# Attention's output and shift transposes move from TensorE and ScalarE to VectorE, and two kinds of PSUM banks trade places at every head

**Profiler page.** One profiled execution on the slowest core, in us unless ns is written; L12 is line 12 of the kernel. 1 busy time (PEld: TensorE's weight loads), 2 busy tenths in 40 slices (PEclk: granted clock), 3 DMA queues, 4 the chain that ended last, 5 costly groups with the idle time before them and its releaser, 6 DMA issues. The chain is left out here.

```text
span 2006.8 us, 47862 instructions
## 1 busy us (share of the span) xinstructions
PE 1951.3 (97%) x16384; PEld 1036.7 (52%) x16384; DVE 1626.5 (81%) x2075; ACT 1374.2 (68%) x2471; POOL 346.9 (17%) x379
## 2 busy tenths in 40 slices
PE   7999999999999999999999999999998799999997
PEld 3543333333333333333333333333687689999997
DVE  6799999999999999999999999994255565555564
ACT  3358888888888888888888888889544422233332
POOL 1361010001000100001000100010024532232233
PEclk9999999999999999999999999999999899999999
DMA  7954355335643454336534554341123677788884
GB/s 266 245 111 92 78 102 115 74 74 97 108 90 74 90 99 106 74 80 102 113 74 74 100 105 90 74 93 54 42 74 131 242 235 227 245 269 297 263 272 113
DMA packets 105849, 264.09 MB, mean 132 GB/s; under 512 B 20896, under 2 KB 52768, under 8 KB 99104
## 3 DMA queue, kind: packets, MB, share of 16 engines
q1 hardware_dynamic: 92624, 245.29, 48.6%
q0 software_dynamic: 13152, 17.83, 4.6%
HBM read 206.95 MB, written 73.94 MB: 140 GB/s over the span
## 5 line engine op out<-in xcount | busy, mean ns | idle before, releaser
L626 DVE TENSOR_REDUCE part_max<-psum 128x1 f32<-128x1024 f32 x1024 | 1240.8, 1222 | 50.6 <-PE psum L750 37.7
L681 ACT ACTIVATE probs<-psum 128x512 f32<-128x512 f32 x2048 | 1111.1, 596 | 145.4 <-PE psum L763 78.2
L763 PE MATMUL psum<-score_q,score_k 50*128 50x512 f32 x2048 | 745.9, 446 | 0.1
L750 PE MATMUL psum<-max_k,max_q 48*128 48x512 f32 x2048 | 737.9, 449 | 0.5 <-DVE part_max L626 0.4
L775 PE MATMUL psum<-probs,v_ones 128*32 128x256 f32 x8192 | 654.1, 391 | 9.4 <-ACT heads_sb L696 9.0
L763 PEld LDWEIGHTS psum<-score_q,score_k 50*128 50x128 f32 x2048 | 306.9, 184 | 404.7 <-ACT probs L681 390.7
L775 PEld LDWEIGHTS psum<-probs,v_ones 128*32 128x32 f32 x8192 | 162.1, 107 | 380.8 <-issue 198.1
L750 PEld LDWEIGHTS psum<-max_k,max_q 48*128 48x128 f32 x2048 | 294.2, 185 | 12.8 <-issue 7.0
L1184 ACT ACTIVATE x_sb<-psum,x_sb 128x512 f32<-128x512 f32 (+1 forms) x160 | 101.6, 636 | 257.8 <-PE psum L1564 243.1
L1583 PE MATMUL psum<-w,h_hi 128*128 128x256 f32 x1120 | 202.1, 279 | 2.7 <-DVE h_lo L1385 2.5
L1583 PEld LDWEIGHTS psum<-w,h_hi 128*128 128x128 f32 x1120 | 178.7, 189 | 13.8 <-DVE h_lo L1385 3.2
(11 more groups left out here) (185 smaller groups left out, 1352.3 us busy)
## 6 DMA issues: line engine op xcount, KB each, us to landing
w<-w_split SPq DMA_DIRECT2D x40, 2048.0 KB, 7.9
max_q<-qk_pieces SPq DMA_DIRECT2D x192, 128.0 KB, 7.2
score_k<-qk_pieces SPq DMA_DIRECT2D x192, 128.0 KB, 4.7
xs<-in_pads SPq DMA_DIRECT2D x33, 528.0 KB, 8.3
qk_pieces<-pieces SPq DMA_DIRECT2D x32, 512.0 KB, 4.6
w_split<-w_pair SPq DMA_DIRECT2D x32, 512.0 KB, 8.8
max_k<-qk_pieces SPq DMA_DIRECT2D x192, 64.0 KB, 8.2
score_q<-qk_pieces SPq DMA_DIRECT2D x192, 64.0 KB, 2.2
```

Source lines behind the costliest of these rows:

```text
L626: nc.vector.tensor_reduce(part_max[:, t, p:p + 1], ps_m[p].rearrange("q b f -> q (b f)"), axis=AXIS.X, op=ALU.max).then_inc(m_read, 1)
L681: nc.scalar.activation(probs[kb % 2][:, chunk * BLOCK:(chunk + 1) * BLOCK], bank_of(at), ACT.Exp, scale=float(HD) ** -0.5).then_inc(exp_do ...
L750: last = nc.tensor.matmul(ps_m[p][:, h, :], max_q[u][rows, t * P:(t + 1) * P], max_k[u][rows, p * BLOCK:(p + 1) * BLOCK], start=True, stop ...
L763: nc.tensor.matmul(bank_of(at), score_k[u][rows, kb * P:(kb + 1) * P], score_q[u][rows, part * BLOCK:(part + 1) * BLOCK], start=True, stop ...
```

**Timings so far.**

| | us |
|---|---|
| median of 3 runs | 1991.43 (1991.3 to 1991.99) |
| the profiled execution, span | 2006.8 |
| TensorE busy in it | 1951.3 (97%) |
| VectorE busy | 1626.5 (81%) |
| ScalarE busy | 1374.2 (68%) |
| GpSimd busy | 346.9 (17%) |

**Task.**

```python
x = x + attn(layernorm(x))          # x: 2 x 2048 tokens x 256, 16 heads of 16 dims
x = x + ffn(layernorm(x))           # 4 experts, the best 2 of each token
# attn, for each of the 2 x 16 heads:
scores = Q @ K.T / sqrt(16)         # 2048 x 2048
A = softmax(scores, axis=-1)
out = (0.6 * A + 0.4 * L) @ V       # L: a fixed band of 7 diagonals
# then out @ Wo.T + bo
```

**Patch.**

* `heads_sb` is turned by one VectorE transpose of 128x512, which works in blocks of 32x32 (`turn_heads`, after the two reductions of `kb` 1). It writes `heads_tok` directly; TensorE's four transposes and ScalarE's copy go.
* For blocks of 32x32 to be enough, the queries of a chunk must be those of one partition quadrant. So Q is projected with its tokens in the order quadrant, tile, row (the moving operand of the Q matmuls has three free dimensions), and the stores of Q write runs of 128 floats in place of 512.
* `shift` gets a layout by halves and is turned by four VectorE transposes of 32x32, one a partition quadrant, into `shift_row` (`turn_shift`, after the two reductions of `kb` 12). TensorE's transpose and ScalarE's copy go, and two DMAs carry what four did.
* The output bank is bank 2 in even heads and bank 3 in odd ones, and the ring takes the other one. So the next head's first `values` no longer waits for `copy_o`; its third score of `kb` 1 does, and the second score of `kb` 1 waits for the exponential two units back in place of three.

```diff
-                            dst = dram["qk_pieces"][qk, head:head + HEADS // KD, :, :, ds((n % BPS) * BLOCK, BLOCK)]
...
+                            if qk == 0:
+                                dst = rows.rearrange("p c (j n) -> p c j n", j=BPS)[:, :, :, ds((n % BPS) * P, P)]
+                                src = src.rearrange("p c (j n) -> p c j n", j=BPS)
...
+                            if qk == 0:
+                                rows = rows.rearrange("p (b j r) -> p j b r", b=BT, j=BPS)
...
+    TURN_AT, INVERT_AT = 1, 2
+
+    FIRST_RING, RING_OF, OUT_OF = ((0, 1, 2), (1, 0, 3)), ((1, 0, 3), (0, 1, 2)), (2, 3)
...
+    def score_bank(u, kb, c):
+        at = CH * kb + c
+        return psum[:, FIRST_RING[u][at % RING] if at < CH else RING_OF[u][(at - CH) % RING], :]
...
             for h in range(ROW_TILES):
-                for c in range(PIECES):
-                    row, first = h * ROW_TILE + STACK + c, c * ST + h * ST // ROW_TILES
-                    sp.dma_start(score_q[u][row:row + 1, :].bitcast(F32).rearrange("o (t q) -> o t q", q=P),
-                                 shift_row[first:first + ST // ROW_TILES, :].bitcast(F32)).then_inc(shift_in[u], 16)
+                row = h * ROW_TILE + STACK
+                sp.dma_start(score_q[u][row:row + PIECES, :].bitcast(F32).rearrange("c (t q) -> c t q", q=P),
+                             shift_row[h * n:(h + 1) * n, :]).then_inc(shift_in[u], 16)
...
-                    sp.wait_ge(exp_done, count_of(shift_unit(n)))
+                    sp.wait_ge(shift_turned, n + 2)
...
+        def turn_shift(m):
+            dve.wait_ge(shift_ready, m + 1)
+            rows = shift[:].rearrange("p h c t -> p (h c t)").bitcast(F32)
+            for q in range(0, P, QUAD):
+                last = nc.vector.transpose(shift_row[:, q:q + QUAD], rows[q:q + QUAD, :])
+            last.then_inc(shift_turned, 1)
+
+        def turn_heads(n):
+            dve.wait_ge(o_copied, n + 1)
+            if not isinstance(n, int) or n > 0:
+                dve.wait_ge(tok_used, n)
+            nc.vector.transpose(heads_tok[:].rearrange("p t e -> p (t e)"), heads_sb[:]).then_inc(heads_turned, 1)
...
+                    if kb == TURN_AT:
+                        turn_heads(n)
+                    if kb == INVERT_AT:
                         invert(n)
...
+                    if kb == SHIFT_AT and not (last and u):
+                        dve.wait_ge(shift_in[u], 16 * SHIFT_DMAS * (i + 1))
+                        turn_shift(n + 1)
...
+        def copy_o(n, u):
+            act.wait_ge(heads_turned, n + 1)
             act.wait_ge(pv_done, ST * (n + 1) + PV_OPEN)
-            nc.scalar.activation(heads_sb[:], ps_o, ACT.Copy).then_inc(o_copied, 1)
+            nc.scalar.activation(heads_sb[:], out_bank(u), ACT.Copy).then_inc(o_copied, 1)
...
+        def scores(n, kb, u, c):
+            if kb == 1 and c == RING - 1:
+
+                pe.wait_ge(o_copied, n + 1)
+            else:
+
+                held = 2 if kb == 1 and c == 1 else RING
+                if not isinstance(n, int) or s_done(n, kb, c) > held:
+                    pe.wait_ge(exp_done, s_done(n, kb, c) - held)
...
-                if kb == 0:
-                    pe.wait_ge(o_copied, n + 1)
...
-                    if kb == HEADS_AT:
-                        wait_bank(heads_unit(n))
-                        pe.wait_ge(o_copied, n + 1)
-                        transpose_heads(bank_of(heads_unit(n))).then_inc(s_ready, 1)
-                    if kb == SHIFT_AT and not ends:
-                        wait_bank(shift_unit(n))
-                        wait_apart(pe, count, shift_ready, n + 2, ones_set, POOL_SET)
-                        transpose_shift(bank_of(shift_unit(n))[0:PIECES * ST, 0:P]).then_inc(s_ready, 1)
```

More of the change, by code:

```diff
@@ L358, in body @@
                         for k in range(KD):
-                            done = nc.tensor.matmul(ps_qk[j], w["qk"[qk]][:, k, m * P:(m + 1) * P],
-                                                    xnT[:, ds(n, 1), k, :].squeeze(1),
+                            rows = xnT[:, ds(n, 1), k, :].squeeze(1)
+                            if qk == 0:
+                                rows = rows.rearrange("p (b j r) -> p j b r", b=BT, j=BPS)
+                            done = nc.tensor.matmul(ps_qk[j], w["qk"[qk]][:, k, m * P:(m + 1) * P], rows,
                                                     start=k == 0, stop=k == KD - 1)
@@ L408, in attend, with s_done, out_bank @@
     RING = 3
[L409 to L428, removed]
+    UNITS = CH * ST
+    TURN_AT, INVERT_AT = 1, 2
+    FIRST_RING, RING_OF, OUT_OF = ((0, 1, 2), (1, 0, 3)), ((1, 0, 3), (0, 1, 2)), (2, 3)
+    def s_done(n, kb, c):
+        return n * UNITS + CH * kb + c + 1
+    def score_bank(u, kb, c):
+        at = CH * kb + c
+        return psum[:, FIRST_RING[u][at % RING] if at < CH else RING_OF[u][(at - CH) % RING], :]
+    def out_bank(u):
+        return psum[:, OUT_OF[u], :]
+    SHIFT_DMAS = ROW_TILES
     PARTS = 2
@@ L458, in attend @@
     BANKS = VB * BLOCKS
-    SHIFT_HALF = 2 * (ST + 1)
     FIRST_SCORES = 2 * LOOK - CH
@@ L469, in v_tiles_before @@
         return spread if half < FIRST_SCORES else min(TILES, TILES - 2 + half - FIRST_SCORES)
-    BANKS_BEFORE_SHIFT = v_tiles_before(SHIFT_HALF) // 2
-    ps_v = [ps_s[r % VB] for r in range(BANKS - 1)] + [ps_o]
+    ps_v = [psum[:, r % VB, :] for r in range(BANKS - 1)] + [psum[:, OUT_OF[1], :]]
     def v_tiles(b, vb):
@@ L779, in values @@
                 last.then_inc(pv_done, 1)
-        def transpose_shift(out):
-            return nc.tensor.transpose(out, shift[:].rearrange("p c t -> p (c t)").bitcast(F32), ident[:])
-        def transpose_heads(out):
-            for c in range(BT):
-                last = nc.tensor.transpose(out[:, c * P:(c + 1) * P], heads_sb[:, c * P:(c + 1) * P], ident[:])
-            return last
         def project_v(r, t):
@@ L821, in _ @@
                 if half >= FIRST_SCORES:
-                    scores(0, 0, 0, half - FIRST_SCORES, False)
+                    scores(0, 0, 0, half - FIRST_SCORES)
                 for vt in range(v_tiles_before(half), v_tiles_before(half + 1)):
@@ L829, in body @@
                 n = 2 * i + u
-                ends = last and u == 1
                 pe.wait_ge(v_in, n + 1)
@@ L843, in body @@
                     if more_scores:
-                        scores(*nxt, 0, ends)
+                        scores(*nxt, 0)
                     if more_maxima:
@@ L847, in body @@
                     if more_scores:
-                        scores(*nxt, 1, ends)
-                    values(n, kb, u, 0, ends)
+                        scores(*nxt, 1)
+                    values(n, kb, u, 0)
                     if more_scores:
-                        scores(*nxt, 2, ends)
+                        scores(*nxt, 2)
                     if more_maxima:
@@ L854, in body @@
                     if more_scores:
-                        scores(*nxt, 3, ends)
-                    values(n, kb, u, 1, ends)
-                    if kb == HEADS_AT:
-                        wait_bank(heads_unit(n))
-                        pe.wait_ge(o_copied, n + 1)
-                        transpose_heads(bank_of(heads_unit(n))).then_inc(s_ready, 1)
-                    if kb == SHIFT_AT and not ends:
-                        wait_bank(shift_unit(n))
-                        wait_apart(pe, count, shift_ready, n + 2, ones_set, POOL_SET)
-                        transpose_shift(bank_of(shift_unit(n))[0:PIECES * ST, 0:P]).then_inc(s_ready, 1)
+                        scores(*nxt, 3)
+                    values(n, kb, u, 1)
         twice(pe, pairs, body)
```

121 lines of the change are left out of this document (42 added, 79 removed).

**Forecast.** TensorE was taken as pacer, VectorE close behind. 31 x (1.16 - 0.12 - 0.06) = 30.4, less 0.3 for `project`, gives 30.1 us: 1991.4 - 30.1 = 1961.3 us, range 1953 to 1977.

**After the run.** Faster: a run takes 0.9% less time than it did.

The changed kernel takes 1973.83 us (median, 1972.62 to 1974.05), the kernel before 1991.45 beside it: a ratio of 0.991, 95% interval 0.9896 to 0.9924. That is 17.6 us faster, where 30.1 were forecast. The profiled execution of the changed kernel took 1973.9 us, with a span of 1972.1.

What follows compares the result with a forecast made beforehand.

Steps and rivals of the forecast that it cites:

- three long halves that go: TensorE's halves with the shift's transpose, the `heads_sb` wait and the heads' transposes lose 0.22, 0.35, 0.59: 1.16 us a head.
- bank exchange: Second score of `kb` 1 waits for the exponential two scores before; late by 0.04 to 0.19 us, 0.12 taken.
- heads turn: VectorE's 128x512 transpose taken as 0.63 us; next reduction 0.45 late, 0.39 free, so TensorE stalls 0.06 us a head.
- shift pieces: Four 32x32 VectorE transposes taken as 0.38 us, no stall; at the other bound, 0.75, a stall of 0.22 us.
- 15.4 us of excess in the span: Profiled span of the kernel before, 2006.8 us, above the median of runs; the difference was carried over to the forecast.
- `project`'s 0.3 us: Q's stores in 512-byte packets for 2 KB, TensorE late by nothing to 1.4 us once; 0.3 taken.
- Its own signs of being right: Reductions step 1.235 us except behind the negated maximum, head 39.7, heads transpose 0.6, four shift transposes 0.4 us.
- a sign of being wrong: TensorE's maxima waiting for line 626 behind a VectorE transpose, among other signs such as a heads transpose above 1 us.
- the forecast's high end, 1975: Each new cost at its high end: 0.19, 0.22, 0.18 a head and 1.4 once; forecast's chance 0.72.
- the 0.39 taken: Lateness of a VectorE reduction that TensorE does not feel: 0.35 us for certain, up to 0.44 perhaps.
- The first, VectorE's added operations not overlapping: Stalls of 0.23 (heads) and 0.67 us (shift) leave 4 us gain, 1987; one stall alone 1966 or 1980; chance 0.12.
- second and third rivals: Q matmuls at half speed, 29 us, or late shift, 24: chance 0.08; heads transpose of 3.0 us, 2033: chance 0.05.

Runs made afterwards that it cites:

- two heads turns: Changed kernel with the heads turn as two 128x256 turns, behind kb 1 and kb 3, reciprocal behind kb 5: 1969.29 us, ratio 0.989 to the kernel before.
- in the wait: Changed kernel with the heads turn moved to behind the first reduction of kb 0: 1970.29 us, ratio 0.989 to the kernel before.
- reversed pieces: Changed kernel with the four 32x32 shift transposes issued in reverse order, last partitions first: 1974.59 us, ratio 0.9914 to the kernel before.
- one shift turn: Changed kernel with one 128x32 transpose for the four 32x32 ones, and eight DMAs for two: 1963.49 us, ratio 0.9857 to the kernel before.
- banks of four heads: Changed kernel with output banks going round every four heads, TensorE's and ScalarE's loops holding four heads for two: 2032.88 us, ratio 1.0197 to the kernel before.
- banks, TensorE without loop: Changed kernel with four-head bank period, TensorE's heads written out, ScalarE still looping over four heads: 2031.36 us, ratio 1.0172 to the kernel before.
- banks, no loop on either: Changed kernel with four-head bank period, TensorE's and ScalarE's heads both written out: 1969.76 us, ratio 0.9892 to the kernel before.

**Why the prediction was right in its range and 12.5 us short.**

Per head, in us:

| term | forecast | measured |
|---|---|---|
| three long halves that go | -1.16 | -1.16 |
| bank exchange | 0.12 | 0.19 (without it, 40.19 to 39.99) |
| heads turn | 0.06 | 0.19 (two turns, 0.17; in the wait, 0.16) |
| shift pieces | 0 | 0.265 (from TensorE's rows) |
| gain | 0.98 | 0.515; 40.71 - 40.19 = 0.52 |

**What bounds.** Right: TensorE paced before and after, and its three long halves went whole. The 15.4 us of excess in the span were rightly carried over. `project`'s 0.3 us was nothing.

**The range.** Its own signs of being right failed: the head is 40.19 us and not 39.7, the turn 0.71 and not 0.6, the pieces 0.83 and not 0.4, and TensorE's maxima are late behind both turns, which it had named as a sign of being wrong. The time is in the range all the same, because the forecast's high end, 1975, has the same three stalls, priced 0.19, 0.22 and 0.18, together 0.59 us a head where 0.645 was measured. So the stalls had been foreseen, and each was taken too small. For the pieces the high end is the bound that the prediction names; for the bank and the heads turn its sizes agree by other ways than the measured ones (below), and that part is luck.

**Shift pieces, the term that failed most.** "I take 0.38, as it is the row of the same arrangement." The four took 0.83, since second to fourth were held: 0.20 each with 0.01 between. The other bound, 0.75 and a stall of 0.22, was the near one. The row of the same arrangement was another operation, of four that all begin on the first partition, while the pieces begin on four groups of partitions. 31 x 0.265 = 8.2 us.

**Heads turn.** "Its length is not in this trace... I take 0.63." It was 0.711. The 0.63 of the earlier trace rows was misread: "+1 forms" says that the mean is of two shapes. Taken apart, the operations of 128x512 take 0.693 us and those of 128x256 0.426:

```profile
L1385 DVE TENSOR_TENSOR h_lo<-x_sb,h_hi 128x512 fp32r<-128x512 f32 x120 | 83.2, 693 | 4.1
```

So the nearest row was 0.69, off by 0.02 and not by 0.08; by the forecast's own sum it makes a stall of 0.12 us and not of 0.06. The 0.08 us of overlap that was taken off, as for the reciprocal, was not had either: it began 0.03 after the reduction. So 0.66 late, not 0.45. What is free was larger than the 0.39 taken: 0.66 - 0.19 = 0.47, which only softened the error. 31 x 0.13 = 4.0 us.

**Bank exchange.** The lateness was rightly placed and sized: 0.09 us (0.44 for 0.35) where 0.12 was taken. The half still grew by 0.19. The late score runs on 0.19 us behind the end of the maxima (612.49 + 0.49 against 612.06 + 0.73), where an ordinary one ends with them; it takes 0.49 us in place of 0.40, and `values` starts 0.42 behind it in place of 0.32. The step from "late by" to "costs" failed. 31 x 0.07 = 2.2 us.

**The balance.** The three terms are 8.2 + 4.0 + 2.2 = 14.4 us, more than the 12.5 that were missing. The 0.3 us for `project` did not come, and behind the last negated maximum 1.1 us went that the sum had left out with the last head. The 0.5 us that remain are less than single runs differ by.

**Rivals.** The first, VectorE's added operations not overlapping, had the right kind for four of the five (second to fourth piece and the heads turn), and the size of one stall (0.23 forecast, 0.19). Its pieces at 0.28 each and 0.67 of stall were too dear. The time lies between its two values for one stall alone, 1966 and 1980, as it lies within the forecast's own, 1957 to 1975; the stalls of each kernel tell them apart, and not the time. Which operations overlap is in the traces of the changed kernel and of the reversed pieces: reductions, the first piece and the reciprocal start about 0.08 us before the end of the operation ahead, and the operations that begin on another quadrant 0.01 to 0.03 behind it. The second and third rivals did not come: Q's matmuls cost nothing, the turn was far below 1.6 us, and the shift's two DMAs take 0.68 us of issue each:

```profile
605.97 1.36 SPq L484 DMA_DIRECT2D score_q<-shift_row  x2
```

**What to carry to other kernels.**

Where one engine sets the pace and another runs close behind, price an insertion on the second by its lateness against the slack of the buffers between them (0.47 us here), over the halves that it needs to recover, and not by its share of busy time. Look for a place where the engine already waits, and for a form that does the same in one instruction on the same partitions. Before lengthening a loop body to gain a few tenths, look at what its jump back costs.

**What the runs showed of the hardware.**

* VectorE operations that had nothing to wait for and read SBUF started 0.03 us after the operation ahead ended (0.01 behind a short one) when they began on another group of 32 partitions than the last one that read SBUF (the heads turn and the second to fourth piece of the changed kernel, the first piece of the reversed ones), and otherwise 0.08 before that end (the heads turn behind the one shift turn and behind the reversed pieces): 0.11 us, moved by the order of four instructions.
* VectorE transposes of 32x32, 128x32, 128x256 and 128x512 floats took 0.20, 0.20, 0.42 to 0.45 and 0.70 to 0.71 us: at 32 columns four times the partitions cost nothing, and more columns did cost (the changed kernel, one shift turn, two heads turns).
* A jump back over a loop body of four heads stopped TensorE for 2.8 us, and TensorE then ran at a granted clock of 0.50 for 10 to 37 us: 7 to 18 us a jump (banks of four heads). With ScalarE's loop alone ScalarE stood for 2.9 us and a jump cost 10 to 15 (banks, TensorE without loop). The same code written out ran without a stall, with a head of 39.99 us (banks, no loop on either).
